# Working 17 of 39 expert slots between the last pair's attention steps, on one core

### What does this kernel compute?

```python
# x (16, 128, 128), encoder_output (16, 77, 128)
x = _layernorm(x + _attn(x, x, x, sa_*, causal=True), ln1_g, ln1_b)
x = _layernorm(x + _attn(x, encoder_output, encoder_output, ca_*, causal=False), ln2_g, ln2_b)
x = _layernorm(x + _moe(x, router_w, router_b, e_w1, e_b1, e_w2, e_b2), ln3_g, ln3_b)

def _moe(x, rw, rb, w1, b1, w2, b2):
    router_weights = softmax(xf @ rw + rb)
    topw, topi = top_k(router_weights, 2)
    topw = softmax(topw)
    combine = zeros((T, 8)).at[arange(T)[:, None], topi].add(topw)
    h = gelu(einsum('td,edf->etf', xf, w1) + b1[:, None, :])
    eo = einsum('etf,efd->etd', h, w2) + b2[:, None, :]
    return einsum('etd,te->td', eo, combine)
```

### What was edited?

The last iterations (from iteration 7 on) are written out as a list FINAL of its own, with banks of its own for pair 7. The steps of the first 17 slots stand in it among the CA and RT steps of pairs 6 and 7; the other 22 slots are worked after it, as before. 17 is the least number of full tiles that the first six pairs can give, so these slots need only the table made from six pairs; a second table covers the rest. Expert weights come with one transfer for each layer and lie in other buffers (over the SA products' operands); the row buffers are a ring of 17. The context of a pair is fetched one pair ahead (step "fetch" in ORDER, after "turn"). The written Gelu activation that was ahead of the slots is dropped.

```diff
+def full_tiles_at_least(tokens):
+    return -(-(TOPK * tokens - EXPERTS * (P - 1)) // P)
...
+    KNOWN = PAIRS - 2
+    EARLY = full_tiles_at_least(KNOWN * 2 * P)
+    LATE = SLOTS - EARLY
...
-        w1 = SA.pt_all[:, :].rearrange("p (e f) -> p e f", e=EXPERTS)
-        w2 = CA.pt_all[:, :].rearrange("p (e c d) -> p e c d", e=EXPERTS, c=FC)
+        w1 = SA.over_km[:, 0:EXPERTS * F].rearrange("p (e f) -> p e f", e=EXPERTS)
+        w2 = SA.over_qm[:, :].rearrange("p (e c d) -> p e c d", e=EXPERTS, c=FC)
...
-        xs = [sb(f"xs{v}", [P, ROW]) for v in range(AHEAD)]
+        RING = EARLY
+        xs = [SA.pt_all[:, v * ROW:v * ROW + ROW] for v in range(RING)]
...
         ORDER = [
...
+            (CA, "turn", 0, 0), (CA, "fetch", 0, 1),
...
+        FINAL = [
+            (SA, "scores", 2, 7), (MOE, "bias_columns", 0, 0), (CA, "turn_heads", 1, 5), (SA, "weights", 0, 7),
...
+            (MOE, "table", 0, 0), (MOE, "rows", 0, 0), (MOE, "rows", 0, 1), (CA, "mix", 0, 6), (SA, "restore", 2, 7),
+            (SA, "restore", 3, 7), (MOE, "first_layer", 0, 0), (CA, "mix", 1, 6), (SA, "turn_heads", 1, 7),
...
+            (CA, "project", 0, 7), (CA, "mix", 3, 6), (MOE, "slot_turn", 0, 0), (CA, "spread_terms", 0, 7),
+            (MOE, "slot_turn", 0, 1), (CA, "turn_heads", 0, 6), (MOE, "slot_hidden", 0, 0), (CA, "norm", 0, 6),
+            (MOE, "rows", 0, 7), (MOE, "slot_turn", 0, 2), (CA, "restore", 3, 6), (CA, "spread_terms", 1, 7),
+            (MOE, "slot_hidden", 0, 1), (MOE, "slot_output", 0, 0), (CA, "turn_heads", 1, 6),
+            (MOE, "slot_turn", 0, 3), (CA, "norm", 1, 6), (MOE, "slot_hidden", 0, 2), (CA, "values", 0, 7),
+            (MOE, "slot_output", 0, 1), (MOE, "slot_turn", 0, 4), (RT, "route", 0, 6), (RT, "gate", 0, 6),
+            (MOE, "slot_hidden", 0, 3), (CA, "scores", 0, 7), (CA, "scores", 1, 7), (CA, "shift", 0, 7),
...
+            (MOE, "slot_output", 0, 3), (MOE, "slot_hidden", 0, 5), (CA, "scores", 2, 7), (CA, "scores", 3, 7),
+            (CA, "weights", 0, 7), (CA, "shift", 1, 7), (MOE, "slot_turn", 0, 6), (CA, "weights", 1, 7),
...
+            (MOE, "slot_hidden", 0, 9), (MOE, "rows", 0, 13), (MOE, "slot_output", 0, 8), (RT, "route", 0, 7),
+            (RT, "gate", 0, 7), (MOE, "slot_turn", 0, 11), (MOE, "slot_hidden", 0, 10), (MOE, "slot_turn", 0, 12),
+            (RT, "choose", 0, 7), (MOE, "slot_hidden", 0, 11), (RT, "second", 0, 7), (MOE, "slot_output", 0, 9),
+            (MOE, "slot_hidden", 0, 12), (MOE, "slot_turn", 0, 13), (RT, "place", 0, 7), (MOE, "rows", 0, 14),
+            (RT, "number", 0, 7), (MOE, "rows", 0, 15), (MOE, "slot_output", 0, 10), (MOE, "count", 0, 1),
+            (MOE, "slot_turn", 0, 14), (MOE, "slot_hidden", 0, 13), (MOE, "table", 0, 1),
...
+            (MOE, "slot_hidden", 0, 16), (MOE, "slot_output", 0, 15), (MOE, "slot_output", 0, 16),
+            (MOE, "rows", 0, 16)]
...
+        def iterations(steps):
+            for i in range(FIRST_ITERATION, PAIRS - 1):
                 iteration(i, steps)
+            for k, step, u, p in FINAL:
+                if step in steps:
+                    steps[step](k, p, u)
...
+            def first_layer(k, n, u):
+                sp.wait_ge(SA.s_s1_ps, PAIRS * 8)
+                sp.dma_start(w1, moe["w1"].rearrange("e d f -> d e f")).then_inc(s_w1, 16)
+            def second_layer(k, n, u):
+                sp.wait_ge(SA.s_s2_ps, PAIRS * 8)
+                sp.dma_start(w2.rearrange("p e c d -> p (e c) d"), moe["w2"].rearrange("e (c f) d -> f (e c) d", c=FC)).then_inc(s_weights, 16)
...
-            act.activation(warm[:, :], half[:, :], ACT.Gelu).then_inc(s_warm, 1)
...
+            def table(k, n, u):
+                dve.wait_ge(s_counts, n + 1)
+                if n == 1:
+                    tiles_of(False)
+                    listed(dve.tensor_tensor(tb.tiles[:, :], tb.tiles[:, :], tb.used[:, :], ALU.subtract))
+                    slots_of(EARLY, LATE, tb.base[:, :])
+                    return
+                tiles_of(True)
+                slots_of(0, EARLY, region9[0:1])
...
-            slots((turned, 2), (weigh, 2), (gated, 0))
+            iterations({"gate": gate, ..., "table": table, "slot_turn": slot_turn, "slot_output": slot_output})
+            slots((lambda n: slot_turn(MOE, n, 0), 2), (lambda n: slot_output(MOE, n, 0), 0))
```

More of the change, by code:

```diff
@@ L35 @@
     pass
+class Slots:
+    pass
 def shape_constants():
@@ L156, in kind @@
             k.ku = t("ku", [P, GROUPS, 2 * keys], F32R)
-            k.qm = t("qm", [P, J, GROUPS, 2 * P], F32R)
-            k.km = t("km", [P, J, GROUPS * 2 * keys + 2], F32R)
+            if k.causal:
+                with nc.sbuf_tensor(f"{name}_qm", [P, J, GROUPS, 2 * P], F32R) as k.qm, nc.sbuf_tensor(f"{name}_km", [P, J, GROUPS * 2 * keys + 2], F32R) as k.km:
+                    pass
+                k.over_qm = t("over_qm", [P, J * GROUPS * 2 * P])
+                k.over_km = t("over_km", [P, J * (GROUPS * 2 * keys + 2)])
+            else:
+                k.qm = t("qm", [P, J, GROUPS, 2 * P], F32R)
+                k.km = t("km", [P, J, GROUPS * 2 * keys + 2], F32R)
             k.vo = t("vo", [keys, 2, GROUPS, 64])
@@ L214, in build @@
         KINDS = (SA, CA)
+        MOE = Slots()
         filler = sb("filler", [P, 2, ROW])
-        w1 = SA.pt_all[:, :].rearrange("p (e f) -> p e f", e=EXPERTS)
-        w2 = CA.pt_all[:, :].rearrange("p (e c d) -> p e c d", e=EXPERTS, c=FC)
+        w1 = SA.over_km[:, 0:EXPERTS * F].rearrange("p (e f) -> p e f", e=EXPERTS)
+        w2 = SA.over_qm[:, :].rearrange("p (e c d) -> p e c d", e=EXPERTS, c=FC)
         ROUTER_OPS = 32
@@ L235, in build, with scattered @@
         yb = [sb(f"yb{v}", [P, D]) for v in range(2)]
-        w1_now = [CA.us[v][:, 0, :] for v in range(2)]
+        w1_now = [SA.pt_all[:, RING * ROW + v * F:RING * ROW + v * F + F] for v in range(2)]
         ys = [SA.us[v // 4][:, 1, v % 4 * D:v % 4 * D + D] for v in range(AHEAD)]
         s_xs, s_scatter = ([sem(f"{n}{v}") for v in range(AHEAD)] for n in ("xs", "scatter"))
+        def scattered(eng, n):
+            eng.wait_ge(s_scatter[n % AHEAD], n // AHEAD * 16 + 16)
         s_w1, s_w1_now = sem("w1_resident"), sem("w1_now")
@@ new lines, in build @@
+        last_home = {**home,
+            (CA, "mix", 0): (6, 5), (CA, "mix", 1): (7, 1), (CA, "norm", 0): (6,), (CA, "norm", 1): (5,),
+            (CA, "scores", 0): (7, 4), (CA, "scores", 1): (7, 4), (CA, "shift", 0): (4,), (CA, "shift", 1): (5,),
+            (CA, "spread_terms", 0): (1, 3), (CA, "spread_terms", 1): (5, 1), (CA, "turn_heads", 0): (2,),
+            (CA, "turn_heads", 1): (1,), (CA, "values", 0): (4,), (CA, "weights", 0): (0, 4),
+            (CA, "weights", 1): (1, 3), (RT, "place", 0): (4,), (RT, "route", 0): (4, 0)}
@@ L299, in iteration, with home_of @@
+        def home_of(p):
+            return last_home if p == PAIRS - 1 else home
         def iteration(i, steps):
@@ L304, in iteration, with slot_bank @@
                         steps[step](k, i + ahead, u)
[L306 to L312, removed]
+        FIRST_ITERATION = -max(o[3] for o in ORDER)
+        def iterations(steps):
+            for i in range(FIRST_ITERATION, PAIRS - 1):
                 iteration(i, steps)
+            for k, step, u, p in FINAL:
+                if step in steps:
+                    steps[step](k, p, u)
+        def slot_bank(n):
+            return (6, (0, 0) if n % 2 == 0 else (3, 3), 7) if n < EARLY else (6 + (n - EARLY) % 2, (0, 1) if n % 2 == 0 else (2, 3), 4 + n % 2)
         def slots(*stages):
             for stage, lead in stages:
-                for n in range(lead):
+                for n in range(EARLY, EARLY + lead):
                     stage(n)
-            for n in range(SLOTS):
+            for n in range(EARLY, SLOTS):
                 for stage, lead in stages:
@@ L340, in turn, with fetch @@
             def turn(k, p, u):
+                if k.causal and after_pair(p):
+                    sp.wait_ge(k.s_xt_ps, p)
+                    load_rows(k, p)
+            def fetch(k, p, u):
                 if after_pair(p):
-                    sp.wait_ge(k.s_xt_ps if k.causal else k.s_ct_ps, p)
-                if after_pair(p) or not k.causal:
-                    load_rows(k, p)
+                    sp.wait_ge(k.s_ct_ps, p)
+                load_rows(k, p)
             def fill(k, p, u):
@@ new lines, in load, with rows @@
+            def load(n):
+                row = sp.value_load(slot_row_i[0:1, n:n + 1], min_val=0, max_val=(EXPERTS + 1) * T_ALL - P)
+                if n >= RING:
+                    scattered(sp, n - RING)
+                if n >= AHEAD:
+                    sp.wait_ge(s_xst_ps, n - AHEAD + 1)
+                sp.dma_start(xs[n % RING], dispatched[bass.ds(row, P), :]).then_inc(s_xs[n % AHEAD], 16)
+            def rows(k, n, u):
+                if n == 0:
+                    sp.wait_ge(s_table, EARLY_OPS)
```

(123 more changed lines are left out.)

251 lines of the change are left out of this document (120 added, 131 removed).

### Where does the old version spend its time?

One profiled execution on the slowest core, in us unless ns is written; L12 is line 12 of the kernel. 1 busy time (PEld: TensorE's weight loads), 2 busy tenths in 40 slices (PEclk: granted clock), 3 DMA queues, 4 the chain that ended last, 5 costly groups with the idle time before them and its releaser, 6 DMA issues.

```text
span 475.8 us, 8890 instructions
## 1 busy us (share of the span) xinstructions
PE 370.1 (78%) x2121; PEld 247.7 (52%) x2121; DVE 306.5 (64%) x1057; ACT 283.7 (60%) x657; POOL 162.5 (34%) x212
## 2 busy tenths in 40 slices
PE   4587699989989999989898998767603999999600
PEld 3234355646546555555456453353302999999600
DVE  6324555777787887788788877555372555555367
ACT  4064379679678678678679679526311555555314
POOL 7323032141431432522522532502220355455522
PEclk9769889999999999999999999975855999999955
DMA  8502132432351351350450450050782122222052
GB/s 249 155 0 45 41 71 54 122 71 47 90 135 33 82 154 23 86 162 7 101 160 3 102 155 9 23 150 12 220 247 50 46 64 64 62 61 56 19 177 88
DMA packets 39370, 41.60 MB, mean 87 GB/s; under 512 B 5018, under 2 KB 32527, under 8 KB 39320
## 3 DMA queue, kind: packets, MB, share of 16 engines
q1 hardware_dynamic: 37048, 36.79, 29.4%
q0 software_dynamic: 2272, 4.24, 2.6%
HBM read 13.66 MB, written 14.79 MB: 60 GB/s over the span
## 4 chain that ended last, share of the span: by engine, by line
PE 34%; DVE 27%; issue 12%; DVEq 7%; ACT 7%; DMA 5%; SPq 3%; POOL 3%; POOLq 0%; ACTq 0%
PE bank L539 7%; PE bank L481 4%; DVEq L990 4%; PE bank L482 4%; PE bank L526 4%; DVE ca_nm L820 3%; PE bank L550 3%; PE bank L507 3%; DVE ca_us L993 3%; PE bank L506 2%; DVE yb L1003 2%; ACT sa_qm L690 2%; SPq L367 2%; DVE sa_nm L820 2%; DMA sa_km<-sa_ku 2%
## 5 line engine op out<-in xcount | busy, mean ns | idle before, releaser
L749 ACT ACTIVATE sa_us<-bank,expert_b 128x128 f32<-128x128 f32 x156 | 44.9, 367 | 47.1 <-PE bank L621 33.0
L1068 POOL TENSOR_SCALAR_AFFINE_SELECT sa_pt<-sa_pt 128x512 f32<-128x512 f32 x64 | 39.0, 636 | 60.2 <-ACT sa_pt L698 60.0
L1100 POOL DMA_INDIRECT results<-sa_us,xs x39 | 41.5, 1064 | 51.2 <-DVE sa_us L1005 47.0
L820 DVE TENSOR_REDUCE sa_nm<-bank 128x4 f32<-128x512 f32 x64 | 41.5, 684 | 14.5 <-PE bank L507 13.9
L621 PE MATMUL bank<-xsT,ca_us 128*128 128x128 f32 x312 | 44.9, 288 | 2.5 <-DVE ca_us L993 1.6
L1091 POOL DMA_INDIRECT dispatched<-r_sent,r_row x32 | 31.8, 994 | 43.2 <-DVE r_sent L946 35.9
L690 ACT CAST sa_qm<-bank 8x512 fp32r<-8x512 f32 x64 | 36.9, 576 | 13.6 <-PE bank L514 11.9
L632 PE MATMUL bank<-ca_pt,sa_us 128*128 x312 | 43.5, 282 | 0.1
L690 ACT CAST ca_qm<-bank 8x512 fp32r<-8x512 f32 x64 | 36.8, 576 | 10.3 <-PE bank L514 9.2
L621 PEld LDWEIGHTS bank<-xsT,ca_us 128*128 128x128 f32 x312 | 39.3, 198 | 5.1 <-issue 3.5
L698 ACT ACTIVATE sa_pt<-bank 128x512 f32<-128x512 f32 x64 | 34.8, 596 | 10.0 <-PE bank L526 10.0
(11 more groups left out here) (210 smaller groups left out, 829.7 us busy)
## 6 DMA issues: line engine op xcount, KB each, us to landing
dispatched<-filler SPq DMA_DIRECT2D x17, 520.0 KB, 4.5
sa_km<-sa_ku SPq DMA_DIRECT2D x32, 128.0 KB, 2.4
sa_qm<-sa_qu SPq DMA_DIRECT2D x32, 96.0 KB
ca_qm<-ca_qu SPq DMA_DIRECT2D x32, 96.0 KB
xs<-dispatched SPq DMA_DIRECT2D x39, 65.0 KB
ca_km<-ca_ku SPq DMA_DIRECT2D x32, 77.0 KB, 2.1
sa_pt<-in_e_w SPq DMA_DIRECT2D x8, 256.0 KB, 4.8
ca_pt<-in_e_w SPq DMA_DIRECT2D x8, 256.0 KB, 5.7
```

The costliest lines, as they stand in the source:

```text
L749: act.activation(hid[b][:, c, :], bank[2 * b + c // 2][:, P * (c % 2):P * (c % 2) + P], ACT.Gelu, bias=b1[:, bass.ds(expert * FC + c, 1)]) ...
L820: dve.tensor_reduce(k.nm[:, u, g, :], bank[home[k, "scores", u][g % 2]][:, :].rearrange("q (j n) -> q j n", j=J)[:, :, 0:k.keys], AX.X, AL ...
L1068: pool.affine_select(out=blockg, in_=blockg, compare_op=ALU.is_ge, fill=0.0, base=0, pattern=[[0, J], [1, P]], channel_multiplier=-1).then ...
L1100: pool.indirect_dma_start(out=results, out_offset=bass.IndirectOffsetOnAxis(ap=xs[v][:, P:P + 1].bitcast(I32), axis=0), in_=ys[v], in_offs ...
```

### What were the times without the change?

| what | before |
|---|---|
| time, three runs | 478.7 us (477.32 to 482.17) |
| the profiled execution | 477.56 us, span 475.8 us |
| busy PE / DVE / ACT / POOL | 370.1 / 306.5 / 283.7 / 162.5 us |
| granted TensorE clock, mean | 0.906 of full speed |
| first row load of a slot lands, first transpose | 362.65 us |
| last CA turn (pair 7) | 303.6 us |

### Did it help?

Change in run time: -2.5%.

The kernel after takes 467.2 us, the median of four runs (466.87 to 467.43), against 479.0 us (477.32 to 482.17): a ratio of 0.975, with a 95% interval of 0.969 to 0.980. So 11.8 us were gained, where 22.7 were forecast. The profiled execution took 467.05 us, its span is 465.3 us.

A forecast was written before the change was run, and what follows sets the result against it. TensorE was taken to bound the slot stage, and a chain of short steps the last pair's stretch, with TensorE idle 31 us. 478.7 - 35.5 + 13 + 3 - 2 gave some 457, leaned to 456 us; range 443 to 469.

The forecast's parts named there:

- The gain of the stage with slots alone: Full slot stage, 360 to 453 us: 17 slots taken out at 2.1 us each, 35.5 us less, all on the path.
- slots that no longer start at a low clock: Slots that started at a clock of 0.50 now find TensorE already running: 2 us less.
- The growth ahead of that stage: Stretch from 288 to 360 us: 36 us of TensorE work enters 31 us idle; 85 us instead of 72, 13 back.
- table loads: ACT alternates Gelu and Exp: nine table loads for one, 10 us of ACT, perhaps 3 us on the path.
- one transfer for a weight layer: Expert weights in one transfer per layer: worth nothing, since nothing long waits for it.
- 13 + 3: Last pair's stretch: 13 us given back at nine tenths TensorE busy, plus 3 us for table loads.
- The rival case: Last pair's chain sets its stretch, which grows by 36 us plus table loads: about 486 us; slower by over 1% 0.08.
- The earlier context: Context of a pair fetched earlier: worth nothing, since nothing long waits for it.

### Why the prediction had the direction right and twice the size

The main cause of the measured outcome is that 17 of the 39 expert slots left the stage in which TensorE works on nothing else, and were worked where it had idle time. With these 17 moved behind all attention steps, and all else of the change kept, the kernel took 476.7 us, against 478.0 before on that chip. With them in between it took 467.2 us, against 479.0. The stage with slots alone went from 80.8 us (39 slots) to 41.2 (22 slots); all that lies ahead of it gave 29.5 of these 39.6 us back.

- **The gain of the stage with slots alone was right.** The forecast took 17 slots at 2.1 us, 35.5 us, and 2 us for slots that no longer start at a low clock, 37.5 in all. It measured 39.6, with TensorE busy 98% in the 41.2 us that are left. In the kernel before, the first 17 slots took 37.3 us of the 80.8, the first four alone 9.9. The other 2.3 us, for which the forecast had no term, come from the 22 that stayed: from the copy of one slot to that of the next they pass in 1.96 us for 2.07, with the clock at full speed in both. Why is open.
- **The growth ahead of that stage was mis-sized, 16 us for a measured 29.5.** That is where the forecast failed. It counted 36 us of TensorE work put into 31 us of idle time and assumed that TensorE would be nine tenths busy, for 13 us, and added 3 for table loads. The work came roughly as forecast, 39.7 us more from the last cross-attention turn (the transpose of pair 7's rows) to the 18th slot, but TensorE was busy for 78% of these 86.9 us and idle for 19.1. The growth has these parts, by the times at which the same steps start in the two traces: -2.2 + 4.3 + 5.8 + 21.6 = 29.5:
  - 5.8 us: the 2 MB transfer of the first expert layer was queued on SyncE behind a filler write and two row loads, which need the dispatch of pair 5. It went out at 305.07 us, at least 20 us after its buffer was free (moved ahead of them it goes out at 284.33 us), and landed 9.3 us later, while DVE and then TensorE stood before the first slot. With only this transfer moved ahead the kernel took 461.1 us, and the 18th slot came 5.8 us earlier. The forecast had said that one transfer for a weight layer was worth nothing, "since nothing long waits for them"; this was read from the kernel before, where nothing in that part could wait for it so early.
  - 4.3 us: the table for the first 17 slots. The forecast had no term for it. It holds DVE for 4.3 us just ahead of pair 7's self-attention, and the last cross-attention turn then comes 4.3 us later against the last self-attention copy (56.5 us for 52.2); it does so too (56.4 us) with the slots behind everything. The sizes agree; that it is the table and not the new order of the steps was not tried on its own. With the slots behind, it was given back later, where the first slots' rows no longer wait for the last dispatch.
  - 21.6 us, for 13 + 3: what is left, from the last turn to the 18th slot, with the slots among pair 7's steps. With the transfer early TensorE is busy 82% there, not 90. With two of the four output matmuls of each of the 17 slots left out, its work fell by 8.6 us and the stretch by 5.1: some six tenths of the work taken away came off the stretch. That short steps which wait for one another in fixed lists make the rest is what this leaves, and was not tried by itself.
  - -2.2 us came ahead of it, and is not shown to be an effect of the change: the last self-attention copy comes at 249.4 to 251.4 us in the kernels that keep the change in that part, and at 251.6 before. With the context's fetch put back it comes at 250.2, and the kernel took 465.9 us (464.4 to 468.7), no different from 467.2.
- **The table loads were counted right; the 3 us set for them are not shown.** There are nine loads for one, 10.3 us of ACT more. With Gelu replaced by Identity in the 17 slots one load is left, and the times stayed: 467.3 us, and 461.1 with the transfer early as well. In the traces the stretch from the first slot to the 18th was 2.5 and 3.4 us shorter, but TensorE's idle time in it was not (15.8 and 15.8 us, 14.4 and 14.3); its busy time for the same matmuls was, at a granted clock of 0.92 for 0.88 and 0.93 for 0.89. With all nine loads and only the context's fetch put back the same stretch was 1.4 us shorter, at 0.91. The Trainium skill, ScalarE: Activation LUTs, section "What ACT_TABLE_LOAD costs", gives 1283 ns for a load and a drain of about 1380 ns beside it for every switch to another set. The trace has the first (1.28 us), but not the second: the last Gelus ahead of one load end at 339.45 us, the load begins at 339.47, and the Exp starts at 340.76, right behind it.
- **The rival case came about in part.** It was that pair 7's chain of short steps, and not TensorE's idle time, sets that stretch, so that it grows by the full 36 us and the kernel takes 486 us (its terms add up to 487). The time did not come near that. But the measured growth, 29.5 us, is nearer to its 36 than to the 16 of the forecast, and pair 7's chain was stretched: from its last cross-attention turn to its router transpose it grew by 19.0 us (40.0 to 59.0), by 12.4 with the transfer early.
- **The earlier context was worth nothing, as forecast,** and so was all that is not the interleaving, taken together: 476.7 us for 478.0, a ratio of 0.998 with an interval of 0.994 to 1.002.

### What carries over to other kernels?

When work is moved into the idle time of a stretch, look for all that must be ready earlier than it used to. Here it was a weight transfer, which nothing had waited for and which became part of the path by its place in an in-order queue, and a table, which now stands ahead of the last pair's attention. A transfer belongs where its buffer comes free, ahead of anything in the same queue that waits for a later event. Idle time in a chain of short dependent steps is not filled to the rate of a stage of independent work: here TensorE was busy 98% in the stage with slots alone, and 78 to 82% where they stand among the last pair's steps.

### What was unexpected of the hardware?

- Eight table loads of 1.28 us were taken out of a stretch in which ACT was busy for 46 of 77 us, and TensorE's idle time in it stayed as it was (14.4 and 14.3 us). None of it could be told in the whole time.
- The same stretch of 385 matmul records took 77.4, 76.0 and 74.9 us in three traces whose granted clock in it was 0.88, 0.91 and 0.92; TensorE's idle time was 15.5 to 15.8 us in all three. A difference of 1 to 3 us between single traces can be the clock's alone.
- Removing 8.6 us of TensorE work from a stretch in which TensorE had 14.4 us idle still shortened it by 5.1 us, some 1 us of which may be the clock. A busy share of 81% does not say that the engine is off the path.
